# A mixture-of-experts tail turned round: rows on partitions in the second product, and float32 instead of split factors

### Which function is being tuned?

```python
mask = jax.nn.one_hot(idx, E, dtype=x.dtype).sum(axis=-2)       # idx: top 2 of 8
h = jax.nn.gelu(jnp.einsum('td,edh->teh', xf, W1) + b1[None], approximate=False)
y = jnp.einsum('teh,ehd->ted', h, W2) + b2[None]
out = jnp.einsum('ted,te->td', y, mf)
x = x + out.reshape(x.shape)
```

### What was edited?

In the units of the last graph, the second product now has the activations as its stationary operand and W2 as its moving one, in plain float32, so that its results have the rows on partitions. There are no hi and lo parts of the activations or of W2 any more. The selection is a factor for each partition, applied as each unit's result is added to x2 on VectorE. The bias b2 is selected by one small product for each chunk. TensorE issues the second product of unit u ahead of the first product of unit u+1, and the first product of unit 0 ahead of the selection's transposes. The sums of graphs 4 to 6 are made on VectorE behind units 1, 9 and 13.

```diff
-    4: ("P", 0), 5: ("P", 1), 6: ("P", 2)}
+    4: ("D", 1), 5: ("D", 9), 6: ("D", 13)}
-SPLIT_AT = (17, FIRST_TILE[1] + 4)        # VectorE: W2 split in hi and lo
...
 # GpSimd
 gather(3, 2, T)
-gather(4, 0, T)
-total(4)
-gather(5, 0, T)
-gather(6, 0, T)
-total(5)
-total(6)
+for q in range(4, LAST):
+    gather(q, 0, T)
...
 # ScalarE, unit(u)
+need(act, d_down, u - 1)
 for c in range(HC):
     act.wait_ge(d_up, HC * u + c + 1)
-    need(act, d_masked[c], u - 1)
     nc.scalar.activation(gd[k][c], U[c], ACT.Gelu, bias=b1_all[:, at:at + 1]).then_inc(d_gelu, 1)
-for c in range(HC):
-    act.wait_ge(d_masked[c], u + 1)
-    need(act, d_down, u - 1)
-    nc.scalar.activation(g_hi[k][c], gm[k][c], ACT.Copy).then_inc(d_hi[c], 1)
...
 # VectorE, unit(u)
-    nc.vector.tensor_tensor(gm[k][c], MASK[k], gd[k][c], ALU.mult).then_inc(d_masked[c], 1)
...
-    nc.vector.tensor_tensor(g_lo[k][c], gm[k][c], f32(g_hi[k][c]), ALU.subtract).then_inc(d_lo[c], 1)
+c2, e = UNITS[u]
+dve.wait_ge(d_down, u + 1)
+dve.wait_ge(bias_added, c2 + 1)
+need(dve, d_added, CT * u)
+for t in range(CT):
+    row = x2_tile(LAST, CT * c2 + t)
+    nc.vector.scalar_tensor_tensor(out=row, in0=Y[u % 2][:, t, :], scalar=sel[:, CT * c2 + t, e:e + 1], in1=row,
+                                   op0=ALU.mult, op1=ALU.add).then_inc(d_added, 1)
...
 # TensorE, unit_up(u): the transposed selection is not made for each unit any more
-for t in range(CT):
-    ins = nc.tensor.matmul(MASK[k][:, P * t:P * t + P], sel_bf[:, CT * c2 + t, e:e + 1].to_broadcast([P, P]), ident_bf[:, :],
-                           start=True, stop=True)
...
 # TensorE, unit_down(u)
-for c in range(HC):
-    pe.wait_ge(d_lo[c], u + 1)
-    hi, lo = w2_hi[:, e, c, :], w2_lo[:, e, c, :]
-    for j, (w, v) in enumerate(((hi, g_hi), (hi, g_lo), (lo, g_hi))):
-        ins = nc.tensor.matmul(YT[c2], w, v[k][c], start=False, stop=(e == E - 1 and c == HC - 1 and j == 2))
+pe.wait_ge(d_gelu, HC * u + HC)
+need(pe, d_added, CT * (u - 1))
+for t in range(CT):
+    for c in range(HC):
+        ins = nc.tensor.matmul(Y[k][:, t, :], gd[k][c][:, P * t:P * t + P], w2_all[:, e, c, :], start=(c == 0), stop=(c == HC - 1))
 ins.then_inc(d_down, 1)
...
 # TensorE, the units
-for u in range(len(UNITS) + 1):
-    if u < len(UNITS):
-        unit_up(u)
-    if u >= 1:
-        unit_down(u - 1)
-    if u == E + 2:
-        turn_back(0)
-turn_back(1)
+unit_up(0)
+...
+for c2 in range(2):
+    sel_rows(c2)
+...
+for u in range(len(UNITS)):
+    unit_down(u)
+    if u == 0:
+        for c2 in range(2):
+            bias_rows(c2)
+    if u + 1 < len(UNITS):
+        unit_up(u + 1)
```

More of the change, by code:

```diff
@@ L145, in gnn_ffn @@
         XT, U, TRF = [bank(0), bank(3)], [bank(1), bank(4)], bank(7)
-        MASK, YT, YB = [bank(0), bank(7)], [bank(2), bank(3)], [bank(5), bank(6)]
+        SELT, BIAS = [bank(0), bank(7)], [bank(3).rearrange("p (t d) -> p t d", t=CT), bank(6).rearrange("p (t d) -> p t d", t=CT)]
         Y = [bank(5).rearrange("p (t d) -> p t d", t=CT), bank(2).rearrange("p (t d) -> p t d", t=CT)]
@@ L246, in gnn_ffn @@
         ident_bf = mem.over("ident_bf", [P, P], BF16, "hN_hi0")
[L247 to L257, removed]
+        b2_rows = mem.over("b2_rows", [E, P], F32, "hN_hi0", 512)
+        selT = mem.over("selT", [E, 2, CH], F32, "hN_lo0")
+        gd = [[rt[c][:, :] for c in range(HC)], [zt[c][:, :] for c in range(HC)]]
         class Scratch:
@@ L347, in gnn_ffn @@
         w_low = sem("w_low")
-        w2_high = sem("w2_high")
-        w2_low = sem("w2_low")
         b1_in = sem("b1_in")
@@ L365, in gnn_ffn @@
         sum_step = sem("sum_step")
-        pool_sum = sem("pool_sum")
         summed = sem("summed")
@@ L371, in gnn_ffn @@
         id_bf = sem("id_bf")
-        b2_raw_in = sem("b2_raw_in")
-        b2_step = sem("b2_step")
+        b2_rows_in = sem("b2_rows_in")
+        bias_full = sem("bias_full")
         selT_full = sem("selT_full")
         selT_made = sem("selT_made")
-        mask_full = sem("mask_full")
         d_up = sem("d_up")
         d_gelu = sem("d_gelu")
-        d_masked = [sem(f"d_masked{c}") for c in range(HC)]
-        d_hi = [sem(f"d_hi{c}") for c in range(HC)]
-        d_lo = [sem(f"d_lo{c}") for c in range(HC)]
+        d_added = sem("d_added")
         d_down = sem("d_down")
-        yT_made = sem("yT_made")
-        yB_full = sem("yB_full")
-        late_summed = sem("late_summed")
+        bias_added = sem("bias_added")
         late_stored = sem("late_stored")
@@ L530, in _ @@
                 if n == STRETCH[1][0]:
-                    sp.dma_start(b2_raw[:, :], b2).then_inc(b2_raw_in, 16)
+                    sp.dma_start(b2_rows[:, :], b2).then_inc(b2_rows_in, 16)
                 for q in [k for k, v in SUMS_AT.items() if v[0] == "F" and v[1] == n - 1 or v == ("G", n - FIRST_TILE[1] + 3)]:
                     store(q)
-            for q in range(LAST):
-                if SUMS_AT[q][0] == "P":
-                    store(q)
             for c in range(2):
-                sp.wait_ge(late_summed, c + 1)
+                for q in range(LAST):
+                    if SUMS_AT[q][0] == "D" and SUMS_AT[q][1] // E == c:
+                        store(q)
+                sp.wait_ge(d_added, CT * E * (c + 1))
                 sp.dma_start(out.rearrange("b (t p) d -> b p t d", p=P)[LAST, :, CT * c:CT * c + CT, :],
@@ L620, in gather @@
                             in_offset=bass.IndirectOffsetOnAxis(ap=y_rows[:, at:at + 1].bitcast(U32), axis=0)).then_inc(got_in[q % 2], 16)
[L622 to L633, removed]
             def graph(b):
@@ L801, in unit @@
                 c2, e = UNITS[u]
+                need(act, d_down, u - 1)
                 for c in range(HC):
                     act.wait_ge(d_up, HC * u + c + 1)
-                    need(act, d_masked[c], u - 1)
                     at = HC * e + c
                     nc.scalar.activation(gd[k][c], U[c], ACT.Gelu, bias=b1_all[:, at:at + 1]).then_inc(d_gelu, 1)
-                for c in range(HC):
-                    act.wait_ge(d_masked[c], u + 1)
-                    need(act, d_down, u - 1)
-                    nc.scalar.activation(g_hi[k][c], gm[k][c], ACT.Copy).then_inc(d_hi[c], 1)
-            def turn_back(c2):
-                act.wait_ge(d_down, E * c2 + E)
-                nc.scalar.activation(yT[c2][:, :], YT[c2], ACT.Copy).then_inc(yT_made, 1)
             input_apply(0)
@@ L829, in _ @@
                 act.wait_ge(selT_full, c2 + 1)
-                nc.scalar.activation(selT[:, c2, :], MASK[c2][0:E, :], ACT.Copy).then_inc(selT_made, 1)
+                nc.scalar.activation(selT[:, c2, :], SELT[c2][0:E, :], ACT.Copy).then_inc(selT_made, 1)
             for u in range(len(UNITS)):
                 unit(u)
-                if u == E:
-                    turn_back(0)
-            turn_back(1)
         @block.vector
@@ L1016, in split_first @@
                 nc.vector.tensor_tensor(w1_all[:, :, HC * P:2 * HC * P], w1_raw, f32(w1_all[:, :, 0:HC * P]), ALU.subtract).then_inc(w_low, 1)
[L1018 to L1024, removed]
             def total(q):
@@ L1171, in step, with add_bias @@
                             convert(LAST, t)
-                if n in SPLIT_AT:
-                    split_second(SPLIT_AT.index(n))
                 totals("F", n)
[L1176 to L1180, removed]
-            def unit(u):
-                k = u % 2
-                for c in range(HC):
-                    dve.wait_ge(d_gelu, HC * u + c + 1)
-                    dve.wait_ge(mask_full, u + 1)
-                    need(dve, d_lo[c], u - 1)
-                    nc.vector.tensor_tensor(gm[k][c], MASK[k], gd[k][c], ALU.mult).then_inc(d_masked[c], 1)
-                for c in range(HC):
-                    dve.wait_ge(d_hi[c], u + 1)
-                    nc.vector.tensor_tensor(g_lo[k][c], gm[k][c], f32(g_hi[k][c]), ALU.subtract).then_inc(d_lo[c], 1)
[L1193 to L1196, removed]
+            def add_bias(c2):
+                dve.wait_ge(bias_full, c2 + 1)
+                nc.vector.tensor_tensor(x2_tile(LAST, CT * c2, CT), x2_tile(LAST, CT * c2, CT), BIAS[c2], ALU.add).then_inc(bias_added, 1)
+            def unit(u):
+                c2, e = UNITS[u]
[6 more added lines that the diff above has]
+                                                   op0=ALU.mult, op1=ALU.add).then_inc(d_added, 1)
             input_norm(0)
@@ L1241, in _ @@
                 step(1, n)
-                if n == STRETCH[1][1] - 2:
-                    small_bias()
+            dve.wait_ge(gate, 7 * LAST + 7)
+            for c2 in range(2):
+                add_bias(c2)
             for u in range(len(UNITS)):
                 unit(u)
-                if u == E + 1:
-                    late_total(0)
-            late_total(1)
+                totals("D", u)
         @block.tensor
@@ L1443, in sel_rows, with bias_rows @@
                 for t in range(CT):
```

(58 more changed lines are left out.)

### What did one profiled run look like?

The page is one execution under the profiler, slowest core; times in us unless marked ns, Lnnn a source line. Parts: engine busy times, 40 slices in busy tenths (PEclk is TensorE's granted clock), DMA queues, the critical chain, the costliest instruction groups (busy, mean ns, idle before and its releaser), DMA issues.

```text
span 716.3 us, 12212 instructions
## 1 busy us (share of the span) xinstructions
PE 646.0 (90%) x3589; PEld 540.5 (75%) x3589; DVE 539.3 (75%) x1191; ACT 355.6 (50%) x664; POOL 362.2 (51%) x348
## 2 busy tenths in 40 slices
PE   2899999999999999999997949999899979798982
PEld 1678788788788778778775849899887768786761
DVE  4577887987987997997888556769726777578893
ACT  2346438337337337437434644655424355647870
POOL 2113322266456556546637603600726777777784
PEclk9999999999999999999999959999999999999995
DMA  9313714023223312312521245673531246652113
GB/s 298 146 59 104 249 60 146 30 82 132 84 68 102 125 51 97 147 49 68 162 45 52 86 144 175 197 218 123 158 110 48 67 119 195 181 140 74 46 46 88
DMA packets 58621, 81.88 MB, mean 114 GB/s; under 512 B 9136, under 2 KB 44606, under 8 KB 58558
## 3 DMA queue, kind: packets, MB, share of 16 engines
q1 hardware_dynamic: 47952, 64.77, 28.0%
q0 software_dynamic: 7168, 14.69, 7.2%
q10 hardware_dynamic: 3438, 1.65, 0.9%
HBM read 57.76 MB, written 23.33 MB: 113 GB/s over the span
## 4 chain that ended last, share of the span: by engine, by line
PE 62%; DVE 14%; POOL 7%; issue 7%; ACT 4%; DVEq 2%; DMA 2%; ACTq 1%; SPq 0%; POOLq 0%
PE banks L1299 21%; PE banks L1292 17%; POOL got L618 7%; PE banks L1425 5%; PE banks L1402 4%; PE banks L1256 4%; PE banks L1472 3%; PE banks L1462 3%; PE banks L1275 2%; DVEq L1135 2%; DVE hN_lo L1191 1%; ACT rt L746 1%; DMA rt<-in_L_ffn_bg_dram 1%; DVE hT L1090 1%; DVE rt L1086 1%
## 5 line engine op out<-in xcount | busy, mean ns | idle before, releaser
L599 POOL DMA_INDIRECT sorted_x<-xr,rows_now x112 | 116.8, 1043 | 94.3 <-DVEq L941 62.2
L1292 PE MATMUL banks<-A,hN_hi 128*128 128x512 f32 x384 | 153.5, 400 | 0.3 <-DVE hN_lo L1003 0.2
L1292 PE MATMUL banks<-A,hN_lo 128*128 128x512 f32 x384 | 150.4, 392 | 0.0
L586 POOL TENSOR_TENSOR zh<-zt,hT 128x512 f32<-128x512 f32 x42 | 55.4, 1320 | 166.7 <-ACT zt L748 166.7
L618 POOL DMA_INDIRECT got<-sorted_y,slots x112 | 114.6, 1023 | 48.8 <-issue 48.8
L734 ACT ACTIVATE ag_hi<-banks 128x512 fp32r<-128x512 f32 x48 | 28.6, 597 | 116.4 <-PE banks L1292 116.4
L1292 PEld LDWEIGHTS banks<-A,hN_hi 128*128 128x128 f32 x384 | 72.4, 189 | 17.3 <-DVE hN_lo L1003 2.6
L1292 PEld LDWEIGHTS banks<-A,hN_lo 128*128 128x128 f32 x384 | 72.4, 188 | 14.5
L1299 PE MATMUL banks<-hT_hi,wh_hi 128*128 128x512 f32 x144 | 60.1, 417 | 5.4 <-DVE hT_lo L867 2.9
L1052 DVE TENSOR_TENSOR ag_lo<-banks,ag_hi 128x512 fp32r<-128x512 f32 x48 | 32.6, 688 | 41.7 <-ACT ag_hi L734 41.1
L1299 PE MATMUL banks<-ag_hi,wi_hi 128*128 128x512 f32 x144 | 58.9, 409 | 2.5 <-DVE ag_lo L1052 2.5
(11 more groups left out here) (214 smaller groups left out, 1492.4 us busy)
## 6 DMA issues: line engine op xcount, KB each, us to landing
stage<-in_adj_dram SPq DMA_DIRECT2D x64, 512.0 KB, 4.2
xg<-sorted_x SPq DMA_DIRECT2D x72, 128.0 KB
sorted_y<-yo SPq DMA_DIRECT2D x36, 256.0 KB, 2.3
out_dram<-x SPq DMA_DIRECT2D x7, 512.0 KB, 5.1
sorted_x<-zeros SPq DMA_DIRECT2D x18, 128.0 KB
sorted_x<-xr,rows_now POOLq DMA_INDIRECT x112
got<-sorted_y,slots POOLq DMA_INDIRECT x112
x<-in_x_dram ACTq DMA_DIRECT2D x2, 512.0 KB, 7.5
```

The costliest lines, as they stand in the source:

```text
L586: nc.gpsimd.tensor_tensor(zh[c][:, :], zt[c][:, :], hidden(l, hT)[:, c, :], ALU.mult).then_inc(zh_done, 1)
L599: nc.gpsimd.indirect_dma_start(out=sorted_x[round_of(b)], out_offset=bass.IndirectOffsetOnAxis(ap=rows_now[:, t, k:k + 1].bitcast(U32), ax ...
L1292: ins = nc.tensor.matmul(AG[c], h[:, t, :], A[b % 2 if b < LAST else 0][:, t, CH * c:CH * c + CH], start=(t == 0 and h is hidden(l, hN_hi) ...
```

### What were the times without the change?

| what | before |
|---|---|
| time, median of 3 runs (lowest to highest) | 720.87 us (718.57 to 721.78) |
| the profiled execution: time, span | 718.07 us, 716.3 us |
| TensorE (PE) busy over the span | 646.0 us, 90% |
| VectorE (DVE) busy | 539.3 us, 75% |
| ScalarE (ACT) busy | 355.6 us, 50% |
| GpSimd (POOL) busy | 362.2 us, 51% |
| 660 to 680 us: PE, DVE, ACT, POOL busy of 20 us; granted clock | 20.0, 16.5, 17.1, 15.5; 1.00 |
| 690 to 700 us: PE, DVE busy of 10 us; granted clock | 6.82, 9.42; 1.00 |
| store of 256 KB (sorted_y), issue to landing | 2.3 us |
| store of 512 KB (out), issue to landing | 5.1 us |

### What was expected?

TensorE was taken to bound the kernel from about 645 us, with VectorE holding up the end. The lost overlap, less what the end gives back, made the span 3.2 us later; minus 1.5 us for splits, +1.7 us: 722.5 us, range 715 to 729.

### Did it help?

Slower: a run takes 0.84% more time than it did.

The changed kernel takes 724.89 us (median of 13 runs, 720.55 to 729.83) against 719.32 us (13 runs of the kernel before beside them, 715.33 to 721.78). The ratio is 1.0084 (95% interval 1.0064 to 1.0105): slower by 0.8%, about 6 us.

What follows compares the result with a forecast made beforehand.

Steps and rivals of the forecast that it cites:

- no change: Likeliest case for the whole kernel: a time within 0.5% of before, 722.5 us; chance 0.40.
- A unit: Last graph's units: TensorE waits for both gelus, so each takes 4.22 us, 1.17 us more than before.
- The start of the units: Gelus behind the selection's copies and bias products after unit 0's second product put unit 1's first product at about 650.7 us.
- What is given back at the end: After the last addition: 2.3 us for the store to land, about 2 us to finish, against 8.8 us before.
- The reason given for it: At the end, GpSimd's sums are gone and graph 6 is stored earlier, so the last store stands nearly alone.
- Leaving out the splits of W2: In the stretches, VectorE saves some 4 us, of which 1.5 us was counted on the path.
- the units' stretch: Fifteen units and the additions end at 715.1 us instead of about 707.5 us, a loss of about 7.5 us.
- The strongest rival: Splits off the path add 1.5 us, second products of 2.05 us add 3.9 us: 728 us; slower by over 0.5%: 0.33.

### Why was the prediction right in its period and too low in its sum?

The kernel got slower by 0.84%, 5.6 us between the medians. The forecast was 1.7 us more, 722.5 us and no change; 724.89 us lies within its range of 715 to 729 us. The main cause is the order on TensorE: the second product of each unit stands right behind its own first product and waits for the gelus between them. With the first product of the next unit issued ahead again, and nothing else altered, the kernel took 705.97 us instead of 724.89 us. The unit's period fell from 4.23 to 3.16 us, so 15 units x 1.07 us = 16 us of that is the overlap. The rest is at least in part the clock, which did not fall in that kernel's profile.

- A unit was forecast at 4.22 us, as the sum of a first product with two gelus (2.37 us), a hand-over (0.06 us) and a routed tile's second product (1.79 us). It measured 4.23 us. This step held.
- The start of the units was forecast: unit 1's first product 8.0 us behind the last routed tile, the last addition 72.4 us behind it. Measured were 11.2 and 79.0 us. This is the step that failed. I counted all of it at full clock, but TensorE stood idle for 2.16 us behind the selection's copies, and its granted clock then was 0.50 for some 13 us. The bias products took 3.8 us and two second products 3.2 and 3.8 us, where all of these take about 2.0 us at a clock of 1.00. With the idle stretch filled by spare products, the clock stayed at 1.00, unit 1's first product came 8.3 us behind the last routed tile, and the last addition came 72.9 us behind it, which is the forecast within 0.5 us. The changed kernel with its sums back on GpSimd has the same idle stretch, and its trace has the same fall. The median fell by less with the stretch filled, from 724.89 to 722.19 us, and the two ratios' intervals overlap, so how often the fall occurs in the timed runs isn't shown. The Trainium skill ("TensorE: Matmul & The Clock Gate", section "What's actually happening") says that a gate sets the array's clock to one of two levels by how busy the engine has lately been; the trace agrees, with levels of 1.00 and 0.50 and the idle stretch ahead of the fall.
- What is given back at the end was right in kind and too small: 2.3 us to land and about 2 us to finish were forecast behind the last addition, and 2.8 us in all were measured, 6.0 us less than before. The store landed in 2.3 us, so 0.5 us was left of the 2 us to finish, which no trace had shown.
- The reason given for it, that GpSimd's sums are gone, was wrong. With the sums back on GpSimd the changed kernel took 726.20 us, and its last store still stood alone: the units end 22 us behind GpSimd's last sum. So the stores come apart as the units end that much later.
- For the kernel before, the sums' place was worth much more than I saw. With the sums moved to VectorE there, and each half of the last graph stored as soon as it is done, it took 708.90 us (ratio 0.9856), 10 us faster. In the traces 5.9 us of that lay at the end and 4.3 us in the units, where VectorE's last two subtractions took 1.29 instead of 6.37 us. The two parts of the change don't simply add up: turning the units costs 0.9% with the sums on GpSimd (726.20 us) and 2.3% with them on VectorE (1.0084 / 0.9856 = 1.023).
- Leaving out the splits of W2 was counted at 1.5 us, and no gain is shown. From the block of transposes to the last routed tiles the two profiled kernels with the splits took 160.7 and 160.3 us, and the four without them 159.0 to 160.7 us. So their 3.5 us on VectorE stood off the path, for the most part.

These errors cancel in part: in the trace the units' stretch was 6.6 us longer than forecast and the end 1.5 us shorter.

The strongest rival, with 728 us, had the splits off the path, which fits, and every second product at 2.05 us. The trace shows 2.05 us, but the next first product starts 1.81 us behind the start of the second (697.48 - 695.67). The last part of it overlaps, and a unit does not get longer by it.

### What carries over to other kernels?

When a step becomes cheaper on three engines, look at the order in which the busiest of them issues it. A product directly behind the one that feeds it waits for everything between them, here 1.07 us more for each unit. In this kernel one swap of two calls turned a loss of 0.8% into a gain of 1.75%. And take a change apart before you judge it: what a part is worth can hang on the rest. The moved sums gained 1.4% in the old kernel, and in the changed one no gain showed.

### What did the runs show of the hardware?

GpSimd's sums held up only some of VectorE's instructions. In the kernel before, these are the durations (ns, min/median/max) of the subtractions, which read two tiles in SBUF, and of the products with the selection, which read PSUM and one tile:

```profile
L1191 DVE TENSOR_TENSOR hN_lo<-gm,hN_hi x16: 677/692/4670, 652.8 to 701.5; 128x512 fp32r<-128x512 f32 x16
```

```profile
L1188 DVE TENSOR_TENSOR gm<-banks,gd x16: 673/691/692, 651.4 to 696.2; 128x512 f32<-128x512 f32 x16
```

And of the additions in the changed kernel with its sums back on GpSimd, which read PSUM and one tile:

```profile
L1151 DVE SCALAR_TENSOR_TENSOR x<-banks,sel,x x64: 339/343/352, 655.4 to 722.1; 128x128 f32<-128x128 f32 x64
```

The subtractions took up to 4,670 ns while GpSimd added, the others never more than 692 and 352 ns, though some of them ran at the same time (products with the selection at 651.45 and 696.22 us, under sums from 646.76 to 652.67 and from 696.11 us; the additions at 691.82 and 696.03 us, under sums from 690.60 to 700.69 us). The Trainium skill ("SBUF — State Buffer", section "Who interferes with whom") says that a VectorE instruction with two SBUF inputs contends with a GpSimd instruction that reads SBUF, and that one with at most one SBUF input does not, outside VectorE's modes with two ports; the trace agrees. So GpSimd's sums did not lengthen the turned units' additions, where they did lengthen the old units' subtractions.

An idle stretch of TensorE did not bring its granted clock down each time. In the kernel before, 2.91 us of idleness ahead of a product at 23.66 us left the clock at 1.00. In the kernel after, 2.31 us ahead of the same product, at 24.55 us, were followed by 0.50 from 26 us on, and 2.16 us ahead of unit 0's second product by 0.50 from 650.5 us on.
